# Attention in a fused kernel: a three-pass Gram product, values times queries over the whole array, norms in column tiles

### What does this kernel compute?

```python
b, n, dim, h = 8, 512, 256, 16            # d = 16 per head
qkv = einsum('bnm,om->bno', layernorm(x), w_qkv)   # split into q, k, v, each (b, h, n, d)
dots = einsum('bhid,bhjd->bhij', q, k)
norm = sqrt(sum(dots * dots, axis=-1, keepdims=True))
attn = dots / maximum(norm, EPS) * norm_g + norm_b
out = einsum('bhij,bhjd->bhid', attn, v)
x = x + layernorm(einsum('bnm,om->bno', merge_heads(out), w_out) + b_out)
# then: x = x + layernorm(soft_moe(layernorm(x)))
```

### Which lines change?

The Gram product takes three passes in every batch, and the halved copy, the kept Gram, its transpose and the addition go away. The second product with `heads` has `heads` as the stationary operand and all 512 tokens as the moving one, so its output has features on the partitions. The sums for the norms are made with `head_sel` stationary, 32 columns wide, one token tile per column tile of the array, and land with heads on the partitions; they are copied, transposed, clamped and inverted, and the root is written out over 16 columns per head and transposed, so that it multiplies the output elementwise. The projection accumulates half by half. The order of the work on TensorE, ScalarE and VectorE is new, also in the last back and around the slots.

```diff
-                if symmetric(b):
-                    pe.wait_ge(xn_halved, b - THIRD + 1)
-                    steps = [(t, i, rhs) for t in range(NT) for i, rhs in ((0, xn_half[:, t, :]), (1, xn_r[:, 0, t, :]))]
-                else:
-                    steps = [(t, i, xn_r[:, j, t, 0:D if j else DZ]) for t in range(NT) for i, j in PASSES]
+                steps = [(t, i, xn_r[:, j, t, 0:D if j else DZ]) for t in range(NT) for i, j in PASSES]
...
-            def transpose_gram(b):
...
-            def outputs(b, first):
...
-                        last = pe.matmul(bank[6 + t // 2][:, at:at + P], qT[:, h, t * P:(t + 1) * P],
-                                         heads[:, h, 1, :], start=True, stop=True)
...
+            def values_times_q(b, h, first=False):
+
+                if h == 0 and not first:
                     pe.wait_ge(proj_ready, b)
...
+                pe.matmul(bank[6 + h][:, :], heads[:, h, 1, :], qT[:, h, :], start=True, stop=True)\
+                    .then_inc(gq_in_psum, 1)
...
-                        last = pe.matmul(bank[3][:, at:at + HPT], qGq[:, h, t * P:(t + 1) * P], head_sel[:],
-                                         start=True, stop=True)
...
+                for h in range(KD):
+                    for t in range(NT):
+                        last = pe.matmul(bank[3][t * QUAD:(t + 1) * QUAD, 0:P], head_sel[:, h * QUAD:(h + 1) * QUAD],
+                                         qGq[:, h, t * P:(t + 1) * P], start=(h == 0), stop=(h == KD - 1),
+                                         tile_position=(0, t * QUAD), skip_group_check=True)
...
+            def transpose_norms(b, first=False):
...
+                pe.transpose(bank[3][:, P:2 * P], norm_t[:], ident[:]).then_inc(norm_in_psum, 1)
+
+            def spread_norms(b, h):
+
+                pe.wait_ge(norm_steps, b * NORM_STEPS + 2 + h)
+                for t in range(NT):
+                    last = pe.transpose(bank[4 + h][:, t * P:(t + 1) * P], qGq[:, h, t * P:(t + 1) * P], ident[:])
+                last.then_inc(inv_in_psum, 1)
 
             def projection(b):
...
+                for h in range(KD):
+                    pe.wait_ge(oT_split, b * KD + h + 1)
+                    for t in range(NT):
+                        for n, (i, j) in enumerate(PASSES):
...
 # TensorE's order in a batch
+                if back:
+                    gram_times_q(b - 1)
                 gram_of_x(b, not back)
...
+                    for h in range(KD):
+                        values_times_q(b - 1, h, first_back)
+                    queries(b, odd, it, 0, end=3)
+                    norms(b - 1, None if odd and not is_batch(b, 1) else sums_through(b - 1, True, it))
+                    queries(b, odd, it, 0, 3)
+                    transpose_norms(b - 1, first_back)
+                    queries(b, odd, it, 1, end=3)
+                    if odd:
+                        value_sums(b)
...
                 gram_times_k(b)
                 if back:
+                    for h in range(KD):
+                        spread_norms(b - 1, h)
                     queries(b, odd, it, 1, 3)
...
 # ScalarE
+            def keep_norms(b):
+                sc.wait_ge(norm_in_psum, 2 * b + 1)
+                act_fn(norm_t[:], bank[3][:, 0:P], ACT.Copy).then_inc(norm_steps, 1)
+
+            def keep_o(b, h, first):
...
+                act_fn(o_n[:, h, :], bank[6 + h][:, :], ACT.Copy).then_inc(o_kept, 1)
+
+            def root_norm(b, h):
+                sc.wait_ge(norm_inverted, b + 1)
+                alone(sc)
+                act_fn(qGq[:, h, :].rearrange("p (a c) -> p a c", a=NT * HPT),
+                       nrm[:, h * NT * HPT:(h + 1) * NT * HPT].unsqueeze(2).to_broadcast([P, NT * HPT, P // HPT]),
+                       ACT.Sqrt, bias=zero_col[:]).then_inc(norm_steps, 1)
...
 # VectorE
-                v.tensor_tensor(gram[:, :, 0:D], bank[2][:, :].rearrange("p (k d) -> p k d", k=KD), gram[:, :, 0:D],
-                                ALU.add).then_inc(gram_added, 1)
...
+            def scale_o(b, h):
+                dve.wait_ge(inv_in_psum, b * KD + h + 1)
+                dve.wait_ge(o_kept, b * KD + h + 1)
+                alone(dve)
+                v.tensor_tensor(o_n[:, h, :], bank[4 + h][:, :], o_n[:, h, :], ALU.mult).then_inc(o_scaled, 1)
...
+                if back:
+                    scale_o(b - 1, 0)
...
+                if back:
+                    scale_o(b - 1, 1)
+                    rest_of_oT(b - 1, not odd, 0)
+                if end:
+                    add_proj(b - 2, 3, NT)
+                if back:
+                    rest_of_oT(b - 1, not odd, 1)
```

More of the change, by code:

```diff
@@ L29, in attention_then_soft_moe @@
     DZ = D + 2
-    HPT = head_pick.shape[1]
+    QUAD = head_pick.shape[1] // KD
+    HPT = QUAD // 4
+    PRODUCTS_OF_Q = 2 * KD
+    NORM_STEPS = 1 + KD
     RING = 4
@@ L617, in _ @@
             load_x2(0)
-            for b in (B - 4, B - 3):
-                store_x2(b)
+            store_x2(B - 4)
             sp.wait_ge(y_ready, 1)
             load_x2(1)
-            store_x2(B - 2)
+            for b in (B - 3, B - 2):
+                store_x2(b)
             attention_finished(sp)
@@ L733, in _, with scale_slots @@
             nc.gpsimd.tensor_scalar(bout_bc[:], bout_bc[:], b_mean[:], None, ALU.subtract).then_inc(bout_centred, 1)
-            keep_stats(2)
-            pool.wait_ge(se_loaded, 64)
-            for h in range(HALVES):
+            def scale_slots(h):
                 for k in range(KD):
@@ L741, in _ @@
                                             ALU.mult).then_inc(se_step, 1)
-            for b in range(3, B):
+            for b in range(2, 5):
+                keep_stats(b)
+            pool.wait_ge(se_loaded, 64)
+            for h in range(HALVES):
+                scale_slots(h)
+            for b in range(5, B):
                 keep_stats(b)
@@ L929, in queries, with gram_times_q, norms @@
                     last.then_inc(qT_in_psum, 1)
-            def gram_times_q(b, first, second):
+            def gram_times_q(b):
                 pe.wait_ge(heads_ready, b + 1)
-                if not first:
-                    pe.wait_ge(oT_split, b * KD)
+                pe.wait_ge(qT_ready, (b + 1) * KD)
                 for h in range(KD):
-                    last = pe.matmul(bank[4 + h][:, :], heads[:, h, 0, :], qT[:, h, :], start=True, stop=True)
-                last.then_inc(gq_in_psum, 1)
-            def outputs(b, first):
-                if not first:
+                    pe.matmul(bank[4 + h][:, :], heads[:, h, 0, :], qT[:, h, :], start=True, stop=True)\
+                        .then_inc(gq_in_psum, 1)
+            def values_times_q(b, h, first=False):
+                if h == 0 and not first:
                     pe.wait_ge(proj_ready, b)
-                for t in range(NT):
-                    for h in range(KD):
-                        at = (t % 2) * D + h * P
-                        last = pe.matmul(bank[6 + t // 2][:, at:at + P], qT[:, h, t * P:(t + 1) * P],
-                                         heads[:, h, 1, :], start=True, stop=True)
-                last.then_inc(o_in_psum, 1)
-            def norms(b, begin=0, end=NT, sums=None):
+                pe.matmul(bank[6 + h][:, :], heads[:, h, 1, :], qT[:, h, :], start=True, stop=True)\
+                    .then_inc(gq_in_psum, 1)
+            def norms(b, sums=None):
                 pe.wait_ge(qGq_ready, b + 1)
@@ new lines, in norms @@
+                last.then_inc(norm_in_psum, 1)
+            def transpose_norms(b, first=False):
+                pe.wait_ge(norm_steps, b * NORM_STEPS + 1)
+                if not first:
+                    pe.wait_ge(norm_clamped, b)
+                pe.transpose(bank[3][:, P:2 * P], norm_t[:], ident[:]).then_inc(norm_in_psum, 1)
[4 more added lines that the diff above has]
+                last.then_inc(inv_in_psum, 1)
@@ L974, in projection @@
             def projection(b):
-                pe.wait_ge(oT_split, b * KD + 1)
                 pe.wait_ge(wout_split, 1)
[L977 to L984, removed]
+                for h in range(KD):
+                    pe.wait_ge(oT_split, b * KD + h + 1)
+                    for t in range(NT):
+                        for n, (i, j) in enumerate(PASSES):
+                            last = pe.matmul(bank[6 + t // 2][:, (t % 2) * D:(t % 2 + 1) * D],
+                                             oT_r[:, i, h, t * P:(t + 1) * P], wout_r[:, j, h, :],
+                                             start=(h == 0 and n == 0 and t % 2 == 0),
+                                             stop=(h == KD - 1 and n == len(PASSES) - 1), skip_group_check=True)
@@ L1122, in last_back_and_first_weights @@
                 b = B - 1
-                gram_times_q(b, False, False)
+                gram_times_q(b)
                 pe.wait_ge(snT_ready, KD * HALVES)
                 logits(0, 0, True)
-                outputs(b, False)
+                norms(b)
```

(145 more changed lines are left out.)

124 lines of the change are left out of this document (36 added, 88 removed).

### Where does the old version spend its time?

The page is one execution under the profiler, slowest core; times in us unless marked ns, Lnnn a source line. Parts: engine busy times, 40 slices in busy tenths (PEclk is TensorE's granted clock), DMA queues, the critical chain, the costliest instruction groups (busy, mean ns, idle before and its releaser), DMA issues.

```text
span 815.9 us, 16587 instructions
## 1 busy us (share of the span) xinstructions
PE 807.2 (99%) x5186; PEld 719.5 (88%) x5186; DVE 695.4 (85%) x1349; ACT 629.5 (77%) x1269; POOL 175.9 (22%) x231
## 2 busy tenths in 40 slices
PE   8999999999999999999999999999999999999997
PEld 7988889888788888887989999999999999999997
DVE  8799989799989989988958888888988889487776
ACT  5577677657777887789668888989898888777775
POOL 0320000033223433452420414141413132000000
PEclk9999999999999999999999999999999999999999
DMA  9422231102223252225003020110202020376893
GB/s 297 158 78 79 89 117 32 48 27 92 103 104 116 91 206 91 78 91 196 24 1 104 1 74 31 46 57 13 90 0 103 0 103 0 104 249 201 275 299 110
DMA packets 55299, 81.16 MB, mean 99 GB/s; under 512 B 3408, under 2 KB 34000, under 8 KB 55120
## 3 DMA queue, kind: packets, MB, share of 16 engines
q1 hardware_dynamic: 55248, 80.53, 29.1%
HBM read 55.35 MB, written 25.17 MB: 99 GB/s over the span
## 4 chain that ended last, share of the span: by engine, by line
PE 91%; DVE 5%; ACT 2%; issue 1%; DMA 1%; SPq 0%; DVEq 0%; ACTq 0%
PE bank L1195 22%; PE bank L1239 17%; PE bank L1304 11%; PE bank L1057 10%; PE bank L1082 10%; PE bank L1066 3%; PE bank L1187 3%; PE bank L926 2%; PE bank L982 2%; PE bank L959 1%; PE bank L854 1%; PE bank L947 1%; PE bank L937 1%; PE bank L876 1%; PE bank L887 1%
## 5 line engine op out<-in xcount | busy, mean ns | idle before, releaser
L1195 PEld LDWEIGHTS bank<-w_r,act_r 128*128 128x128 f32 x1536 | 199.3, 190 | 11.3 <-issue 0.7
L1195 PE MATMUL bank<-w_r,act_r 128*128 128x256 f32 x1536 | 202.7, 282 | 0.0
L1082 PE MATMUL bank<-disp_r,y_r 128*128 128x512 f32 x384 | 103.2, 405 | 0.5 <-DVE disp_r L2351 0.2
L1057 PE MATMUL bank<-yT_r,snT 128*128 128x512 f32 x384 | 100.3, 397 | 0.0
L2563 DVE TENSOR_TENSOR act_r<-act,act_r 128x512 fp32r<-128x512 f32 x112 | 83.1, 748 | 19.2 <-ACT act_r L1766 19.2
L1304 PE MATMUL bank<-eo_r,comb_r 128*128 128x258 f32 x768 | 92.1, 282 | 0.0
L1304 PEld LDWEIGHTS bank<-eo_r,comb_r 128*128 128x128 f32 x768 | 92.0, 189 | 0.0
L1239 PE MATMUL bank<-snT,w_op 128*128 128x512 f32 x336 | 87.7, 395 | 0.2 <-DVE act L2557 0.2
L1057 PEld LDWEIGHTS bank<-yT_r,snT 128*128 128x128 f32 x384 | 71.6, 188 | 16.4 <-issue 0.5
L1082 PEld LDWEIGHTS bank<-disp_r,y_r 128*128 128x128 f32 x384 | 67.7, 189 | 12.9 <-DVE disp_r L2351 0.8
L1766 ACT ACTIVATE act_r<-act 128x512 fp32r<-128x512 f32 x112 | 70.9, 633 | 10.1
(11 more groups left out here) (235 smaller groups left out, 1645.6 us busy)
## 6 DMA issues: line engine op xcount, KB each, us to landing
combine_scratch<-comb SPq DMA_DIRECT2D x64, 256.0 KB, 2.0
stage<-in_w SPq DMA_DIRECT2D x16, 1024.0 KB, 5.2
stage<-combine_scratch SPq DMA_DIRECT2D x4, 2048.0 KB, 9.1
snT<-combine_scratch SPq DMA_DIRECT2D x4, 2048.0 KB, 9.4
slots_eo<-in_x_t SPq DMA_DIRECT2D x8, 512.0 KB, 6.3
x_scratch<-stage SPq DMA_DIRECT2D x8, 512.0 KB, 3.2
x<-x_scratch SPq DMA_DIRECT2D x8, 512.0 KB, 4.0
x_d<-x_scratch SPq DMA_DIRECT2D x8, 512.0 KB, 9.4
```

Source lines behind the costliest of these rows:

```text
L1057: last = pe.matmul(bank[m % 2][:, :], snT[:, i, k, m * S:(m + 1) * S], yT_r[:, j, k, :], start=(n == 0), stop=(n == len(steps) - 1))
L1082: last = pe.matmul(bank[4 + k][:, :], y_r[:, i, t, k * P:(k + 1) * P], disp_r[h][:, j, t, :], start=(n == 0), stop=(n == len(fill_steps) - 1))
L1195: done = pe.matmul(bank[BH + 2 * f + c // 2][:, (c % 2) * D:(c % 2 + 1) * D], act_r[:, tile, a, c * S:(c + 1) * S], w2_r[:, w, j, :], star ...
```

### What were the times without the change?

| | |
|---|---|
| time, median of 3 runs | 817.55 us (817.19 to 817.61) |
| span of the profiled execution | 815.9 us |
| TensorE (PE) busy | 807.2 us, 99% |
| VectorE (DVE) busy | 695.4 us, 85% |
| ScalarE (ACT) busy | 629.5 us, 77% |
| GpSimd (POOL) busy | 175.9 us, 22% |
| chain that ended last | PE 91%, DVE 5%, ACT 2% |

### Faster or slower?

Change in run time: +0.90%.

The kernel got slower: 824.6 us as the median of four executions (823.69 to 825.44), against 817.38 us before, also of four. The ratio is 1.0090, with a 95% interval of 1.0076 to 1.0104. The time lies 10.3 us above the predicted one and outside the range.

A forecast was written before the change was run, and what follows sets the result against it. TensorE was taken to bound the attention stage; its work falls by 8.4 - 2.6 = 5.8 us and 2.5 us of stall is given back, so 817.38 us becomes 814.3 us, range 810.5 to 819.0.

The forecast's parts named there:

- 0.3 us of stall a batch, 2.5 in all: Attention batches: projection waits behind the norm chain's scaling, rounding and remainder, 0.3 us a batch, 2.5 us in all.
- above nine tenths busy: VectorE: drops the transposed add but stays more than nine tenths busy.
- TensorE's own saving: TensorE's work over eight batches: 8.4 us saved less 2.6 us for the Gram product, 5.8 us in all.
- The sum: TensorE in batches with a third Gram pass: 1.05 us saved against 0.53 us added, 0.52 us a batch saved.
- forecast 2.90: Gram product of batches 3 to 7: from 16 passes in 1.93 us to 24 in about 2.90 us.
- forecast 0.5: Norm sums in column tiles: the four tiles overlap, an estimated 0.5 us instead of 1.58 us a batch.
- the 1.05 forecast: TensorE in each of eight batches: norms, their transpose and the output product together take 1.05 us less.
- The slower case: Norm sums: column tiles run serially, norms cost 1.7 us, nothing won, end about 824 us; chance of slower 0.23.

The follow-up runs named there:

- The first order tried for the hand-over: New kernel with last attention batch and last back reordered: batch 5's addition before the norms, remainder before output scaling in batch 7, inverse and roots earlier; 823.24 us.
- the second order: New kernel with roots and inverse earlier, batch 5's addition complete before the slots, y behind both output scalings, q's second half kept before output rounding; 820.39 us.

### Why was the prediction wrong?

**The main cause.** The new orders around the last attention batch leave TensorE waiting in the hand-over from attention to the mixture. In the two profiled executions the kernels are 0.96 us apart when TensorE starts batch 7 and 7.27 us apart 60 us later, so 6.3 of the 7.3 us between the spans are made there. About 4.7 of them are waits, net of what TensorE saves there, and 1.6 are a lower granted clock (0.59 over 4 us) behind one of the waits; the mean clock was below 1.000 in two of four executions. With other orders in that stretch alone, the arithmetic left as it is but for the batch with which the roots of batch 6 are taken, the kernel took 820.39 us instead of 824.6, and its stretch 55.1 us instead of 59.5. So 4.2 of the 7.2 us between the medians come from the new order: its waits, and the lower clock that followed. The rest of the hand-over, about 2 us against the kernel before, stayed; the wait for the first dispatch of the mixture (1.7 us) is in it. Whether another order would remove it too wasn't tried.

**"0.3 us of stall a batch, 2.5 in all" is the step that failed.** It took every back as a steady one. Between 18 and 200 us TensorE stood idle for 10.2 us in the new kernel and for 2.0 before, 8.3 us more and not 2.5. The trace of the new kernel has three kinds of stall:

- In batch 7 VectorE makes y, the normalised input of the mixture, ahead of the remainder for the head product (1.64 us of wait on TensorE), and the copy of q is late (0.5 us). The first product of the last back is 2.78 us behind the kernel before, 1.8 us more than the start of the batch was.
- In the last back two small square roots, which y needs, were put between the exponentials. They bring two more table loads of 1.28 us on ScalarE, and TensorE waits 1.17 us before it spreads the minima and 0.2 us for the rounded y. With the roots ahead of the exponentials alone the kernel took 822.31 us, 2.3 us less. TensorE also waits 1.83 us there for the first dispatch.
- In the steady batches TensorE waits about 0.5 us each for the remainder ahead of the head product (2.9 us in six batches, between 0.2 and 1.0 us each). That is near the 0.3 reckoned, but the wait stands at the head product and not at the projection, behind which the prediction put it. Without the scaling of the outputs in six batches the kernel took 820.86 us, two batches took 34.87 us instead of 35.62, and the six from the first product of batch 1 to that of batch 7 took 105.55 instead of 108.62. So the scaling costs 0.37 us a batch in those two and 0.5 on the mean of six. It takes VectorE two steps of 0.68 us and lengthens the chain as well; the run doesn't tell the two apart. VectorE was forecast to stay above nine tenths busy, and was busy for 29.86 of 35.62 us, 84%.

**TensorE's own saving was half of what was forecast.** The sum gave 0.52 us a batch where the Gram product gets its third pass. The single terms held: 2.87 us for the Gram product (forecast 2.90), 1.72 for the outputs, 0.57 for the norms in column tiles (forecast 0.5), 0.12 for their transpose. But with TensorE never idle two batches need 34.87 us instead of 35.33, which is 0.23 a batch. The neighbours got longer: from its own start to that of the next group, a group of three query instructions takes 0.80 to 0.82 us, where one of six took 1.47 before and one of three 0.77, and the head product takes 1.51 for 1.43. The forecast added up only the instructions that the change names. In batches 1 and 2, whose Gram product was left as it was, TensorE's time without its waits fell by 0.9 and 1.0 us, near the 1.05 forecast.

**So the sum ran like this.** In batches 1 and 2 the distance between the kernels falls from 0.70 us to -0.05: a saving of about 1 us each against waits of 0.95 and 0.22. In batches 3 to 6 it grows to 0.96, as a saving of 0.23 us is less than what the scaling costs. Over the six, the kernel before takes 108.36 us (19.39 to 127.75) and the new one without the scaling 105.55: TensorE's saving is 2.8 us where 4.2 were forecast for these batches, and the stall that goes with the scaling costs 3.1. The 0.70 us at the start of batch 1 go with the new order, which puts the first product with `heads` ahead of the Gram product, where TensorE waits 1.5 us for VectorE (0.65 before, at the Gram product); kernels with the same first batches start batch 1 at 19.54 to 20.09 us, against 19.39 before, so the size is uncertain. The forecast of 5.8 us less work and 2.5 us of stall became no gain in the six batches and 6.3 us of loss behind them.

**The slower case had the right time and the wrong reason.** It gave about 824 us for column tiles that run one after the other. They overlap: sixteen instructions over 128 columns in 0.57 us. The Trainium skill, in the page "TensorE: Matmul & The Clock Gate", section "Part 3: Packing small matmuls — row/col tiling", says that small products in different tiles of the array run concurrently, and lists a speedup of 2.38 for three column tiles; the trace agrees that they do, with 0.57 us where a serial run at the pace of a 128-column pass was reckoned at 1.7.

**What two of the experiments refuted.** The first order tried for the hand-over removed the wait of the head product and gained 1.4 us only (823.24 us), because the transposes of y then waited 2.4 us for the copy of q, at a granted clock of 0.70 behind it. Alone, that would have fitted a loss spread over all batches; the second order, which also took away the wait for q, gained 4.2 us in the hand-over and refutes this. The remainder for the head product put first in six batches made the kernel 2.0 us slower (826.59 us): the projection then waited 4.4 us for the output. So the steady wait can't be blamed on that order. VectorE owes TensorE two results in the 2.6 us between the end of the transposes (87.57 us in one batch of the new kernel) and the projection (90.19), the remainder and the scaled, split output. That only their sum counts is a reading of these two traces and was not tested by itself.

### What carries over to other kernels?

When a change reorders engines, price the places where the steady pattern ends, the first and last batch and the hand-over to the next stage, by themselves: each has its own list of what TensorE needs next, and here six steady batches were nearly even while one hand-over lost 6.3 us. Where TensorE never idles, a saving on it counts only up to the slack of the chain that now runs beside it, so put the length of that chain (copy, transpose, clamp, invert, root, transpose, scale, round, remainder) beside the work that covers it before counting the saving. Don't put a 0.3 us root between exponentials: here two of them brought two table loads of 1.28 us, and moving them gave back 2.3 us.

### What was not expected of the hardware?

A wait of TensorE can be followed by a lower clock, and then it costs more than its length. In the profiled execution of the new kernel TensorE sat idle for 1.83 us before 164.04 us. Windows of the new kernel over that stretch (columns: length; busy PE, PEld, DVE, ACT, POOL; clock; DMA share; GB/s), and then of the kernel with the inverse of the mixture's first sum made earlier, where the wait is split in two:

```profile
160.00:164.00 4.00, 2.21 (x10) 1.45 (x8) 3.90 (x11) 3.99 (x10) 1.09 (x1) 1.00 0.00 0
164.00:168.00 4.00, 3.96 (x15) 3.28 (x16) 3.13 (x8) 3.84 (x12) 1.79 (x2) 0.59 0.38 131
```

```profile
160.00:164.00 4.00, 3.17 (x17) 2.32 (x16) 3.90 (x13) 3.99 (x8) 0.70 (x1) 1.00 0.00 0
164.00:168.00 4.00, 3.13 (x21) 2.51 (x21) 2.91 (x9) 3.84 (x14) 1.80 (x2) 1.00 0.38 131
```

At a granted clock of 0.59, near the lower of the two levels (1.2 of 2.4 GHz), six logit products took 2.70 us, in the kernel before 1.66. It does not happen each time: of the four executions of the new kernel those with a mean granted clock of 0.998 took 825.32 and 825.44 us, those with 1.000 took 823.87 and 823.69, so the dip is worth about 1.6 us. The trace gives the same: six logit products, four transposes and the projection from 164.45 us on took 6.38 us from start to start, against 4.76 in the kernel before. That the wait brings the dip is inferred from what stands before it. A wait of 1.64 us in batch 7 of the same execution was followed by a granted clock of 1.00, and the kernel with the split wait, at full clock, still took 824.09 us, no less than the new kernel's executions at 1.000. The dip goes far to explain why the spread of the new kernel (1.75 us) is four times that of the kernel before (0.42 us), but it is not the only source of spread: with the first other order in the hand-over, executions at a mean clock of 1.000 took 822.44 to 823.54 us.
